# Moving three code tiles and the first key placements to the SyncE queue in a fused attention and NF4 feed-forward kernel

## The diff under test

Code tiles 0 to 2 are loaded by SyncE's queue, tile 0 ahead of all inputs, tile 1 ahead of `wkv`, and tile 2 behind the last part of `xT`. The six placements of the first section's keys are moved from GpSimd's queue to SyncE's, ahead of the stores of K's parts. GpSimd's loads start with tile 3; tiles 3 and 4 wait for the last part of `xT`, tile 5 for K's low part, tile 6 for the placed keys. The two lists of interleaving and the list of scalings are new.

```diff
--- before.py
+++ after.py
@@ -227,11 +227,17 @@
 
         @block.sync
         def _(sp):
+            def load_codes(n):
+                sp.dma_start(codes(n), t["codes"][n, :, :]).then_inc(codes_in[n], 16)
+
+            load_codes(0)
             sp.dma_start(xTo[:], t["xTo"]).then_inc(xTo_in, 16)
             sp.dma_start(wq[:], t["wq"]).then_inc(wq_in, 16)
+            load_codes(1)
             sp.dma_start(wkv[:], t["wkv"]).then_inc(wkv_in, 16)
             for kc in range(KC):
                 sp.dma_start(xT[:, kc, :], t["xT"][kc * P:(kc + 1) * P, :]).then_inc(x_in[kc], 16)
+            load_codes(2)
             sp.dma_start(k_stack[STACK:STACK_ALL, :, :].bitcast(U16),
                          t["rows"][:, 0:T].unsqueeze(1).to_broadcast([XROWS, G, T])).then_inc(rows_in, 16)
             sp.dma_start(q_stack[STACK:STACK_ALL, :, :].bitcast(U16),
@@ -249,8 +255,14 @@
                 row += copies * HD
             for part in range(3):
                 sp.dma_start(t["q_scr"][part, :, :, :].rearrange("d g n -> g d n"), q_parts[:, part, :]).then_inc(q_stored, 16)
-            for part, done in enumerate((part_h, part_m, part_l)):
+            row = STACK
+            for done, parts in ((part_h, 1), (part_m, 2), (part_l, 3)):
                 sp.wait_ge(done, 3)
+                row -= parts * HD
+                for g in range(SEC_G):
+                    sp.dma_start(k_stack[row:row + parts * HD, g, :],
+                                 k_parts[g * HD:(g + 1) * HD, 0:parts, :]).then_inc(k_in[0], 16)
+            for part in range(3):
                 sp.dma_start(t["k_scr"][:, part, :, :].rearrange("d g n -> g d n"), k_parts[:, part, :]).then_inc(k_stored, 16)
 
             def load_queries(s):
@@ -294,28 +306,18 @@
         def _(pool):
             def load_codes(n):
 
-                if n in (1, 2, 3):
-                    pool.wait_ge(x_in[(0, 2, 3)[n - 1]], 16)
-                elif n == 4:
+                if n in (3, 4):
+                    pool.wait_ge(x_in[KC - 1], 16)
+                elif n == 5:
+                    pool.wait_ge(part_l, 3)
+                elif n == 6:
                     pool.wait_ge(k_in[0], 16 * STACK_DMAS[0])
-                elif 4 < n < AHEAD:
-                    pool.wait_ge(k_in[1], 16 * STACK_DMAS[1])
                 elif n >= AHEAD:
                     made(pool, n - AHEAD, "rising")
                 if n >= 14:
                     pool.wait_ge(v_proj, 2)
                 pool.dma_start(codes(n), t["codes"][n, :, :]).then_inc(codes_in[n], 16)
 
-            def place_keys():
-
-                row = STACK
-                for done, parts in ((part_h, 1), (part_m, 2), (part_l, 3)):
-                    pool.wait_ge(done, 3)
-                    row -= parts * HD
-                    for g in range(SEC_G):
-                        pool.dma_start(k_stack[row:row + parts * HD, g, :],
-                                       k_parts[g * HD:(g + 1) * HD, 0:parts, :]).then_inc(k_in[0], 16)
-
             def load_scales(n):
 
                 if n >= NSCALE:
@@ -324,14 +326,11 @@
                                t["scales"][n, :, :].unsqueeze(0).to_broadcast([BLOCK, 2, B])).then_inc(scales_in[n % NSCALE], 16)
 
             AHEAD = 7
-            load_codes(0)
             pool.memset(eps[:], EPS).then_inc(consts, 1)
             pool.memset(v_ones[:, :, :, HD:32], 1.0).then_inc(consts, 1)
             ready = 0
-            for n in range(1, NB):
+            for n in range(3, NB):
                 load_codes(n)
-                if n == 3:
-                    place_keys()
                 if n == 10:
                     pool.dma_start(x1[:], t["x_own"]).then_inc(xo_in, 16)
                     pool.dma_start(bo[:], t["bo"].rearrange("(a n) -> a n", a=1).to_broadcast([P, D])).then_inc(xo_in, 16)
@@ -834,16 +833,16 @@
             mm.then_inc(down_s, 1)
 
 
-ACT_TERMS = (3, 0, 4, 0, 1, 0, 0, 1, 9, 0, 0, 2, 1, 1, 2, 2, 0, 0, 1, 1, 2, 0, 0, 0, 0, 2, 0, 0, 1, 0, 2, 1, 1, 0, 1, 4,
-             4, 3, 4, 4, 3, 2, 3, 1, 2, 1, 15)
-
-DVE_STEPS = (2, 0, 3, 0, 1, 0, 4, 0, 0, 0, 0, 0, 0, 0, 0, 0, 0, 0, 0, 1, 0, 0, 2, 1, 1, 1, 1, 0, 1, 1, 1, 1, 1, 1, 3, 11,
-             4, 10, 5, 5, 3, 20)
+ACT_TERMS = (5, 2, 0, 0, 0, 0, 0, 3, 13, 1, 1, 1, 2, 1, 1, 0, 0, 2, 2, 0, 0, 1, 0, 0, 0, 1, 0, 1, 0, 0, 2, 1, 0, 0, 2, 3,
+             5, 3, 3, 3, 3, 2, 3, 1, 2, 0, 14)
+
+DVE_STEPS = (4, 1, 0, 0, 0, 0, 8, 0, 0, 0, 0, 0, 1, 0, 0, 0, 0, 0, 0, 2, 0, 0, 1, 2, 1, 1, 1, 0, 1, 1, 1, 1, 1, 1, 3, 9,
+             4, 10, 4, 5, 2, 19)
 
 MAX_ROUNDS = (12, 1, 1, 1, 1, 1, 1, 1, 1, 1, 1, 1, 1, 0, 0, 0, 0, 0, 0, 0, 0, 0, 0, 0)
 
 
-SCALED_AFTER = (0, 0, 0, 0, 2, 2, 2, 1, 1, 1, 1, 1, 1, 1, 1, 1, 1, 1, 1, 1, 2)
+SCALED_AFTER = (0, 0, 0, 0, 0, 2, 2, 2, 2, 1, 1, 1, 1, 1, 1, 1, 1, 1, 1, 1, 2)
 
 SCALES_WITH = (0, 0, 0, 0, 0, 1, 1, 1, 1, 1, 1, 1, 1, 1, 1, 1, 1, 1, 1, 1, 6)
```

## The computation

```python
q = jnp.dot(x, Wq)                      # x: 1024 x 512, 32 heads of 16
kv = jnp.dot(x, Wkv)                    # 8 groups, each shared by 4 heads
weights = softmax(where(causal, -inf, q @ k.T) / sqrt(16))
x = layernorm(x + dot(weights @ v, Wo) + bo)

def dequant_nf4(q, absmax, shape):
    w = NF4_CODE[q.reshape(-1)].reshape(-1, 64) * absmax[:, None]
    return w.reshape(shape)
Wg, Wu, Wd = ...                        # 1792x512, 1792x512, 512x1792
h = silu(x @ Wg.T) * (x @ Wu.T)
x = layernorm(x + h @ Wd.T)
```

## The kernel as it stood

| | |
|---|---|
| median of 3 runs | 187.09 us (186.03 to 187.35) |
| profiled execution, own time | 187.47 us |
| its span on the slowest core (core 3) | 185.7 us |
| spans of the cores | 178.5 to 185.7 us |
| TensorE matmul busy | 129.5 us (70%) |
| VectorE (DVE) busy | 126.2 us (68%) |
| ScalarE (ACT) busy | 116.6 us (63%) |
| GpSimd (POOL) busy | 31.9 us (17%) |
| HBM read | 30.15 MB |

### Its profile

The page is one execution under the profiler, slowest core; times in us unless marked ns, Lnnn a source line. Parts: engine busy times, 40 slices in busy tenths (PEclk is TensorE's granted clock), DMA queues, the critical chain, the costliest instruction groups (busy, mean ns, idle before and its releaser), DMA issues.

```text
span 185.7 us, 2625 instructions; the slowest of 8 cores (178.5 to 185.7 us)
## 1 busy us (share of the span) xinstructions
PE 129.5 (70%) x1006; PEld 70.2 (38%) x1006; DVE 126.2 (68%) x156; ACT 116.6 (63%) x135; POOL 31.9 (17%) x58
## 2 busy tenths in 40 slices
PE   0099995008990999699949964628999996445780
PEld 0096494002330546355735542113444473121220
DVE  0005107765995689999998358799377888999713
ACT  2026039980600588939995799969749789999000
POOL 4002102401440000260424221203121101110000
PEclk9999999855555559966995897555899999999576
DMA  7899994756989900099888625626506433333001
GB/s 134 229 326 296 201 278 152 147 145 163 178 188 345 363 18 0 15 295 291 295 329 328 273 62 181 232 94 217 235 2 226 113 113 120 113 113 113 0 0 56
DMA packets 10429, 32.38 MB, mean 174 GB/s; under 512 B 1520, under 2 KB 2480, under 8 KB 10192
## 3 DMA queue, kind: packets, MB, share of 16 engines
q0 software_dynamic: 6704, 23.99, 39.9%
q1 hardware_dynamic: 3712, 8.22, 17.8%
HBM read 30.15 MB, written 1.44 MB: 170 GB/s over the span
## 4 chain that ended last, share of the span: by engine, by line
PE 37%; DMA 22%; DVE 19%; ACT 9%; issue 8%; SPq 2%; POOL 1%; DVEq 0%; ACTq 0%
PE ps L808 15%; DMA xT_sb<-xT 7%; DMA w_all<-codes 6%; DMA q_stack<-neg_max 6%; ACT ring L352 6%; DVE ring L501 4%; PE ps L723 4%; PE ps L687 4%; PE ps L768 4%; DMA k_stack<-k_parts 4%; DVE w_all L513 4%; PE ps L832 3%; DVE row_max L591 3%; DVE w_all L507 3%; PE ps L741 3%
## 5 line engine op out<-in xcount | busy, mean ns | idle before, releaser
L352 ACT ACTIVATE ring<-w_all 128x1024 f32<-128x1024 f32 (+1 forms) x63 | 63.3, 1051 | 28.7 <-DMA w_all<-codes 25.5
L444 ACT ACTIVATE probs<-ps 128x1024 f32<-128x1024 f32 (+1 forms) x24 | 20.8, 881 | 18.2 <-PE ps L723 18.0
L501 DVE SCALAR_TENSOR_TENSOR ring<-ring 128x1024 f32<-128x1024 f32 x21 | 25.6, 1218 | 8.3 <-ACT ring L352 8.3
L496 DVE TENSOR_SCALAR w_all<-w_all 128x1024 f32<-128x1024 int32 x21 | 14.6, 696 | 23.4 <-ACT ring L352 23.4
L808 PE MATMUL ps<-w_all,x1T 128*128 128x512 f32 (+1 forms) x64 | 27.3, 585 | 2.9 <-ACT x1T L467 2.9
L323 POOL DMA_DIRECT2D scales_sb<-scales x21 | 12.4, 589 | 84.3 <-DVE w_all L513 84.3
L507 DVE SCALAR_TENSOR_TENSOR w_all<-ring 128x1024 f32<-128x1024 f32 x21 | 25.6, 1218 | 1.8 <-ACT ring L352 1.7
L591 DVE TENSOR_REDUCE row_max<-ps 128x1 f32<-128x1024 f32 (+2 forms) x24 | 22.4, 947 | 5.6 <-PE ps L693 5.4
L513 DVE SCALAR_TENSOR_TENSOR w_all<-w_all,scales_sb 128x1024 f32<-128x1024 f32 x21 | 25.4, 1216 | 0.0
L832 PE MATMUL ps<-w_all,hidT 128*128 128x512 f32 x28 | 16.1, 712 | 9.3 <-DVE w_all L513 9.3
L687 PE MATMUL ps<-k_stack,q_stack 111*128 111x512 bf16 (+1 forms) x32 | 13.7, 479 | 12.1 <-DMA k_stack<-k_parts 12.1
(11 more groups left out here) (62 smaller groups left out, 109.8 us busy)
## 6 DMA issues: line engine op xcount, KB each, us to landing
w_all<-codes POOLq DMA_DIRECT2D x21, 512.0 KB, 7.3
scales_sb<-scales POOLq DMA_DIRECT2D x21, 512.0 KB, 5.0
xT_sb<-xT SPq DMA_DIRECT2D x4, 512.0 KB, 13.8
wq_sb<-wq SPq DMA_DIRECT2D x1, 1024.0 KB, 8.2
wo_sb<-wo POOLq DMA_DIRECT2D x1, 1024.0 KB, 11.9
k_scr<-k_parts SPq DMA_DIRECT2D x3, 256.0 KB
wkv_sb<-wkv SPq DMA_DIRECT2D x1, 512.0 KB, 11.5
k_stack<-rows SPq DMA_DIRECT2D x1, 512.0 KB, 19.6
```

The lines of the kernel that those rows point to most:

```text
L352: act.activation(of, source, ACT.Prelu, bias=b, scale=a, alpha=alpha).then_inc(term_d, 1)
L444: act.activation(probs[:, g % 2, ROUND_AT[i]:ROUND_AT[i] + ROUND_N[i]], ps[:, bank:bank + 2, :].rearrange("p a n -> p (a n)")[:, 0:ROUND_N ...
L496: dve.tensor_scalar(clipped(n), codes(n), CLIP[0], CLIP[1], ALU.max, ALU.min).then_inc(clip_d, 1)
L501: dve.scalar_tensor_tensor(slot(n, "inner"), slot(n, "falling"), FALLING_CAP, slot(n, "inner"), ALU.max, ALU.add).then_inc(step_d, 1)
```

## A guess before measuring

The prediction took transfer waits to bound the first 43 us, and VectorE to set what the lead is worth at the end. About 4 us at gate and up plus about 1 us made 5 us: 187.1 to 182.2 us, range 178.3 to 186.3.

## Measured

Change in run time: -5.0%.

The kernel after takes 178.35 us (median of 4 runs, 177.42 to 181.56) against 187.22 us of before (186.03 to 188.11), a ratio of 0.950 with a 95% interval of 0.937 to 0.963. The profiled execution took 177.90 us; its spans are 172.2 to 176.1 us, where those of before were 178.5 to 185.7 us. Ratios leave out executions in which one die (cores 0 to 3, or 4 to 7) ran over 1% longer than the other at a lower clock, or that took over 1.5% more than the fastest of their kernel; where an experiment is left with one execution, it has no interval.

The account below looks back on a forecast made before the run.

Parts of the forecast that it names:

- The copy of K 6.5 us earlier: Before attention: ScalarE's copy of K's projection follows that projection at about 23.5 us instead of 30.17, 6.5 us earlier.
- The first reduction 3 to 5 us earlier: Start of the maxima stretch: first reduction 3 to 5 us earlier, with three more VectorE decode steps already behind it.
- Gate and up move by about 4 us: After attention: gate and up, filled by TensorE, move with the end of attention, about 4 us.
- a loss in the maxima stretch: Maxima stretch: part of the lead may be lost, with DMA share already 0.96 and granted clock 0.50; no size.
- five decode steps fewer: After the attention rounds: five decode steps fewer fall there, set against a loss in the maxima stretch; no size.
- The last decode stretch 1 us shorter: Last decode stretch, filled by VectorE: 19 steps instead of 20, about 1 us.
- Nothing counted behind the last decode step: End of the kernel: the forecast gave no term to anything after VectorE's last decode step.
- The placement of the keys: SyncE's queue, ahead of attention: risk that the keys' placements wait behind Q's stores and the rows; no own size.
- The slower way: Inputs wait behind 1 MB of codes, placements wait, later tiles starve ScalarE: 190 us; slower by over 1% 0.08.

## Looking back

### Why the prediction had the way right and the size too small

Forecast were 182.2 us, 4.9 us less than before; the kernel took 178.35 us, 8.9 us less.

The main cause is the early arrival of code tile 1. Before, ScalarE had to do terms of tile 1 ahead of its copy of K's projection, and the tile came at 26.37 us, so the copy started at 30.17 us although K's projection was done at about 23 us. After, the tile is there at 12.78 us and the copy starts at 24.09 us. With only the three code loads moved, and keys and lists as before, the kernel took 182.62 us against 187.50 us, 0.970 of before (0.961 to 0.978): 4.9 us of the 8.9. The rest goes with the new lists of interleaving: both moves (code loads and key placements) with the old lists took 182.58 us in one execution, the whole change 178.35 us. On the slowest cores most of that rest lies at the end of the kernel, 1.5 us in the last decode stretch and 2.3 us in the last eight matmuls.

Point by point:

- **The copy of K 6.5 us earlier.** Right: 6.1 us.
- **The first reduction 3 to 5 us earlier, since VectorE has three more decode steps ahead of it.** Right: 3.4 us by the medians of the cores (43.3 to 39.9), 4.1 us by the slowest cores.
- **Gate and up move by about 4 us.** Mis-sized, and the first step that failed: they moved by 6.3 us (124.2 to 117.9), 5.6 us on the slowest cores. The prediction took the lead at the first reduction for the whole lead, and set a loss in the maxima stretch against five decode steps fewer behind it, without a size for either. The loss came, 1.0 us (the first exponential is only 2.4 us earlier, 60.0 to 57.6). But from the first exponential to gate and up the cores need 60.2 us instead of 63.5, and that term was missing. It goes with the new lists, as the cores need 63.4 us with the code loads alone moved and 63.7 us with both moves and the old lists.
- **Why that stretch is shorter** is only in part known. It is not the decode work done ahead of it: VectorE has done 16 steps ahead of the first exponential instead of 11, and ScalarE 23 terms instead of 18, but four of the five come off what is left behind the start of gate and up, and the stretch itself holds 34 steps instead of 35 and 31 terms instead of 32, about 1.2 us less for VectorE. All of the gain lies between the first and the last exponential (41.7 us instead of 46.7); from there to gate and up it takes 1.6 us more. The order of the work, or TensorE's clock (below), must make up the rest.
- **How gate and up's lead divides.** With the old lists they start at 118.4 us (code loads alone) and at 120.0 us (both moves), with the new ones at 117.9 us, and at 117.7 us in a second profile of the same kernel. So 4.2 to 5.8 us of the 6.3 belong to the code loads. Two kernels that are the same up to there differ by 0.9 us at this point, so the division is not known more finely.
- **The last decode stretch 1 us shorter, with 19 steps instead of 20.** A little small: 1.5 us (20.66 to 19.15 us from the end of gate and up to the last eight matmuls).
- **Nothing counted behind the last decode step.** The second step that failed, a term put at nothing: on the slowest cores the last eight matmuls of the down projection took 5.97 us before and 3.69 us after. Before, TensorE had been busy for 1.95 us of every 4 us from 158 us on, waiting for VectorE's tiles, and its granted clock fell from 1.00 to 0.50, the lower of its two levels (1.2 and 2.4 GHz), just ahead of those eight. With additional matmuls in the gaps of the kernel before, the clock stayed at 1.00 and the same eight, starting at the same 174.41 us on the same core, took 3.67 us. That shows the clock as the cause of the 2.3 us on that core. Four of the eight cores of before lost only about 0.2 us, since their clock fell one tile sooner and was back within their last twelve matmuls; the slowest of them has a span of 184.2 us against 185.7 us of the slowest core, so in that execution the kernel's time lost some 1.5 us by it rather than 2.3. The page "TensorE: Matmul & The Clock Gate" of the Trainium skill, section "What's actually happening", says that a hardware monitor lets either half or all of the clock pulses through, by how busy the array has been. This case's rows agree, with the clock at 0.50 or 1.00 on either side of each change, but for two cores of one execution (of the kernel before with nine matmuls added), which also ran at 0.81.
- **When the clock falls goes with the lists.** In two profiles of the kernel after and in the one with its keys placed by GpSimd's queue, all with the new lists, the last eight took 3.67 us on all 24 cores; with the old lists and both moves they took 5.73 to 5.93 us on all 8. With the new lists the clock is low for 3.4 to 6.8 us between 151 and 164 us on 17 of the 24 cores, where each tile leaves 4 us for 2 us of work and nothing is lost, and does not fall at all in the down projection on the other 7. Why is not settled: the second tile of the down projection comes 2.7 us after the first there instead of 3.8 us, but that was not tried alone.
- **The placement of the keys.** The prediction named it as a risk only. With the placements put back on GpSimd's queue the kernel took 177.85 us, 0.945 of before (0.935 to 0.955), the same as with them on SyncE's. It is no part of the gain.
- **The slower way (inputs held up behind 1 MB of codes, later tiles late).** It did not come about. The query projection starts at 11.57 us instead of 9.51 us, and K's projection ends 0.9 us later. That 0.9 us is paid, as the copy of K now starts right behind its projection; the prediction had allowed up to 1 us for it.

The sum of the slowest cores: 5.6 us at the start of gate and up, 0.5 in it, 1.5 in the last decode stretch, 2.3 in the last eight matmuls, less 0.3 behind them, is 9.6 us; the forecast had 4 and 1.

A rival that stands open: that a part of the gain between the first exponential and gate and up comes from TensorE's clock. In the maxima stretch, from the first reduction to the first exponential, the clock was 0.50 on every core of before and after, so it makes no difference there. In the stretch behind it the mean clock was 0.84 before, 0.80 with both moves and the old lists, and 0.87 after (medians of the cores). Two cores of the second profile of the kernel after, core 3 and core 5, from their first exponential to gate and up (stretch, its length, busy us and instructions of TensorE, its weight loads, VectorE, ScalarE and GpSimd, then the mean granted clock, the DMA share and GB/s):

```profile
56.80:116.50 59.70, 41.87 (x720) 24.69 (x718) 52.61 (x71) 51.52 (x62) 15.19 (x26) 0.90 0.70 221
56.00:119.10 63.10, 46.41 (x720) 26.94 (x718) 53.21 (x71) 51.73 (x62) 15.21 (x26) 0.77 0.67 205
```

The same work takes 3.4 us longer where the clock is lower. Where the mean clock was between 0.83 and 0.88, thirteen of fifteen cores with the new lists need 59.6 to 61.1 us (the other two 63.6), and the seven cores with the old lists need 62.1 to 63.7 us. So the lists bring some 2 us at about the same clock; what the clock adds, and whether it is the cause or follows from less waiting, was not tried. Nine matmuls added in TensorE's gap ahead of the first maxima round gave 0.987 (0.978 to 0.996) of the time of before, but left the mean clock of this stretch at 0.81 and its length at 63.6 us, so they do not decide it; their gain was there already ahead of the first reduction, as it was in a kernel without them.

### What to carry to other kernels

Where one engine's program interleaves background work with work on the path, look for background operations that wait for their own data ahead of a path operation: one late 512 KB tile held up a copy by 6 us, and loading it and two others earlier brought 4.9 us of the kernel's time, though it delayed the inputs by 0.9 us. When such steps move ahead of a mark, measure the gain at the next point where all of the work has to be done, not at the mark. And ask what TensorE's clock will be in the last operations, above all where it has been waiting for tiles half of the time: eight matmuls cost 2.3 us more when they began at the lower level.

### What was not expected of the hardware

The granted clock fell in a stretch in which TensorE did 1.95 us of work and was idle for 2.05 us in turn, with no longer gap ahead of it; with the gaps filled it did not fall. The down projection of the kernel with both moves (code loads and key placements) and the old lists on core 7 shows the turn (timeline, TensorE):

```profile
157.20 1.95 PE L831 MATMUL ps<-w_all,hidT 128*128 128x512 f32 x4 [2.05 <-DVE w_all L512]
161.21 1.95 PE L831 MATMUL ps<-w_all,hidT 128*128 128x512 f32 x4 [2.05 <-DVE w_all L512]
165.22 2.48 PE L831 MATMUL ps<-w_all,hidT 128*128 128x512 f32 x4 [2.05 <-DVE w_all L512]
168.82 5.92 PE L831 MATMUL ps<-w_all,hidT 128*128 128x512 f32 x8 [1.12 <-DVE w_all L512]
```
